# Set-up ahead of a token tower: x loaded first in 20 pieces, small loads and first y loads from ScalarE's queue, A's blocks in 7 loads

**Trace summary.** How to read it: one execution, slowest core, us unless ns; L and a number is a source line. 1 busy time by engine, 2 the same in 40 slices (tenths; PEclk the granted TensorE clock), 3 DMA queues, 4 the chain that set the end, 5 groups by cost and what they waited for, 6 DMA issues and landing times.

```text
span 2917.1 us, 98111 instructions
## 1 busy us (share of the span) xinstructions
PE 2728.7 (94%) x29427; PEld 2217.2 (76%) x29427; DVE 2688.8 (92%) x5344; ACT 2528.8 (87%) x6077; POOL 1930.1 (66%) x2168
## 2 busy tenths in 40 slices
PE   0999999999999999999999999999999969878887
PEld 0888888888888888888888888888888857754444
DVE  6999999999999999999999999999999974549998
ACT  0999999999999999999999999999999921219998
POOL 0787887878788787878878787887878720002333
PEclk9999999999999999999999999999999965559999
DMA  6000000000000000000000000000000000000000
GB/s 140 10 10 10 10 10 10 10 10 10 10 10 10 10 10 10 10 10 10 10 10 10 10 10 10 9 10 10 10 10 10 9 1 0 0 0 6 7 7 9
DMA packets 149453, 34.60 MB, mean 12 GB/s; under 512 B 147726, under 2 KB 148238, under 8 KB 148558
## 3 DMA queue, kind: packets, MB, share of 16 engines
q1 hardware_dynamic: 149436, 34.40, 6.2%
HBM read 9.94 MB, written 2.10 MB: 4 GB/s over the span
## 4 chain that ended last, share of the span: by engine, by line
PE 83%; issue 8%; DVE 3%; POOL 3%; DMA 1%; SPq 1%; ACT 0%; POOLq 0%; DVEq 0%; ACTq 0%
PE bank L1054 39%; PE bank L1070 27%; PE bank L1042 10%; POOL xs L477 2%; PE bank L1036 1%; DMA xs<-in_x 1%; PE bank L1160 1%; PE bank L1143 1%; PE bank L1148 1%; PE bank L1153 1%; DVE xs L870 1%; PE bank L1199 1%; PE bank L1139 1%; POOL xs L484 0%; SPq L368 0%
## 5 line engine op out<-in xcount | busy, mean ns | idle before, releaser
L418 POOL TENSOR_TENSOR ptlo<-pt,pthi 128x375 f16<-128x375 f32 x1640 | 1458.5, 899 | 475.2 <-ACT pthi L516 475.1
L1054 PE MATMUL bank<-ablklo,h0hi 125*128 125x150 f16 (+1 forms) x4920 | 1168.9, 238 | 0.0
L1054 PE MATMUL bank<-ablkhi,h0hi 125*128 125x150 f16 (+1 forms) x4920 | 1132.9, 241 | 0.9 <-DVE h0lo L748 0.9
L1054 PE MATMUL bank<-ablkhi,h0lo 125*128 125x150 f16 (+1 forms) x4920 | 1128.4, 239 | 0.0
L748 DVE SCALAR_TENSOR_TENSOR h0lo<-bank,h0hi 125x384 f16<-125x384 f32 x1640 | 903.5, 551 | 68.1 <-ACT h0hi L511 12.1
L516 ACT ACTIVATE pt<-bank 128x375 f32<-128x375 f32 x1640 | 803.2, 490 | 76.0 <-PE bank L1054 3.0
L511 ACT ACTIVATE h0hi<-bank 125x384 f16<-125x384 f32 x1640 | 828.9, 506 | 7.1 <-PE bank L1042 7.1
L516 ACT ACTIVATE pthi<-bank 128x375 f16<-128x375 f32 x1640 | 800.0, 488 | 0.0
L761 DVE SCALAR_TENSOR_TENSOR q<-bank,col,abar 128x375 f32<-128x375 f32 x1230 | 736.0, 598 | 1.0 <-PE bank L1070 0.9
L1042 PEld LDWEIGHTS bank<-w0b,yt 72*128 72x128 f16 x4920 | 400.1, 100 | 226.2 <-DMA yt<-ylo 67.4
L772 DVE TENSOR_REDUCE hbar<-q 128x750 f32 (+1 forms) x615 | 567.8, 923 | 0.2
(11 more groups left out here) (199 smaller groups left out, 2502.2 us busy)
## 6 DMA issues: line engine op xcount, KB each, us to landing
yt<-yhi SPq DMA_DIRECT2D x820, 8.8 KB
yt<-ylo SPq DMA_DIRECT2D x820, 8.8 KB
xs<-in_x SPq DMA_DIRECT2D x10, 720.7 KB, 20.6
xcur<-xs SPq DMA_DIRECT2D x205, 35.2 KB, 2.2
out<-xs SPq DMA_DIRECT2D x16, 128.0 KB, 2.0
ew<-in_ew SPq DMA_DIRECT2D x3, 512.0 KB
bn1row<-in_bn1t SPq DMA_DIRECT2D x1, 320.0 KB, 3.4
bn2row<-in_bn2t SPq DMA_DIRECT2D x1, 160.0 KB, 4.8
```

Of the source, the lines that this page charges most:

```text
L418: pool.tensor_tensor(ptlo[:, s % PBUF, :], pt[:, s % PBUF, :], pthi[:, s % PBUF, :], ALU.subtract)\
L1054: mm = pe.matmul(bank[2 + s % 2][:, c0:c0 + width], h[:, s % HBUF, b * C:(b + 1) * C], a[0:BLOCK, ABASE[b]:ABASE[b] + width], start=first, ...
```

**Old kernel.**

| What | Value |
|---|---|
| median of 3 runs | 2920.67 us (2919.9 to 2921.64) |
| the profiled execution's own time | 2919.32 us |
| its span in the profile | 2917.1 us |
| PE, DVE, ACT, POOL busy | 94%, 92%, 87%, 66% of the span |
| chain of waits, by engine | PE 83%, issue 8%, DVE 3%, POOL 3%, DMA 1%, SyncE's queue 1% |
| DMA in the first fortieth of the span | 60% busy, 140 GB/s; near 0 afterwards |
| x, 10 loads of 720.7 KB | median 20.6 us from issue to landing |
| the x columns of one iteration, SBUF to SBUF, 35.2 KB | median 2.2 us from issue to landing |

**Computes.**

```python
def layer(x, A, W, b, g, be, m, v, relu):     # x: (128, 64, 75, 3) at first
    x = einsum('btvc,co->btvo', x, W)
    x = einsum('uv,btvo->btuo', A, x)
    x = (x + b - m) * (g * rsqrt(v + EPS)) + be
    return maximum(x, 0) if relu else x
h = layer(layer(layer(x, ..., True), ..., True), ..., False).mean(axis=2)
h = h + attention(layernorm(h))               # 64 wide, causal, over 64 frames
h = h + experts(layernorm(h))                 # 8 experts, top 2, 64 -> 256 -> 64
```

**Patch.** x is loaded first on SyncE's queue, in 20 loads instead of 10. The small loads go out from ScalarE's queue. The first x columns of an iteration are copied as soon as the first x load has landed, and the first y product comes before the transpose of the weights. The loads for the later stages wait for that product. ScalarE splits y's high part right after its scale `sx` is known, and issues the first eight y loads itself; VectorE takes the low part and the copy of the transposed weights earlier in its chain. `ahi` and `alo` become halves of one tile, so that a piece of A is copied to both block matrices in one DMA: 7 instead of 14. The order of VectorE's work up to the reductions of x is unchanged.

```diff
@@ -51,7 +51,7 @@
 ITERS = -(-TOKENS // STEP)
 PADDED = ITERS * STEP
 XCOLS = 2 * CIN * HALF
-XLOADS = 10
+XLOADS = 20
 YFEATS = 4 * CIN + 2
 STACK = GROUPS // 2
 YUSED = YFEATS * STACK
@@ -145,10 +145,10 @@
         w0x = sb("w0x", [YFEATS, C], F16)
         w0b = sb("w0b", [YROWS, STACK * C], F16)
         ascaled = sb("ascaled", [V, V])
-        ahi = sb("ahi", [V, V], F16)
-        alo = sb("alo", [V, V], F16)
-        ablkhi = sb("ablkhi", [P, ACOLS], F16)
-        ablklo = sb("ablklo", [P, ACOLS], F16)
+        asplit = sb("asplit", [V, 2, V], F16)
+        ahi, alo = asplit[:, 0, :], asplit[:, 1, :]
+        ablk = sb("ablk", [P, 2, ACOLS], F16)
+        ablkhi, ablklo = ablk[:, 0, :], ablk[:, 1, :]
         vareps = sb("vareps", [P, 2 + C + D])
         root = sb("root", [P, 2 + C + D])
         newton = sb("newton", [P, 2 + C + D])
...
@@ -345,48 +346,44 @@
         LATE = [(causal, "causal"), (iota8, "iota8"), (w2, "w2"), (wq, "wq"), (wk, "wk"), (wv, "wv"), (wot, "wot"),
                 (wg, "wg"), (eb1, "eb1"), (ew2, "ew2"), (eb2, "eb2")]
 
+        per = PADDED * CIN // XLOADS
+
+        def load_y(eng, half, parts):
+
+            for k, part in parts:
+                eng.dma_start(yt[CIN * STACK * k:CIN * STACK * (k + 1), half * YPAD:half * YPAD + GROUP],
+                              part[half * CIN * HALF:(half + 1) * CIN * HALF, :]).then_inc(yt_in[half], 16)
+
+        high = ((0, yhi), (1, yhi))
+        low = ((2, ylo), (3, ylo))
+
         @block.sync
         def _(sp):
-            for t, name in SMALL:
-                sp.dma_start(t[:, :], dram[name]).then_inc(s_par, 16)
-            sp.dma_start(bn1row[:, :, :], dram["bn1t"].partition_broadcast(P)).then_inc(s_par, 16)
-            sp.dma_start(bn2row[:, :, :], dram["bn2t"].partition_broadcast(P)).then_inc(s_par, 16)
-            per = PADDED * CIN // XLOADS
             for n in range(XLOADS):
                 sp.dma_start(xs[0:V, n * per:(n + 1) * per], dram["x"][:, n * per:(n + 1) * per]).then_inc(x_in[n], 16)
+
+            def load_x(columns):
+
+                sp.dma_start(xcur[:, :], xs[0:V, columns]).then_inc(xcur_in, 16)
+
+            sp.wait_ge(x_in[0], 16)
+            load_x(slice(0, XCOLS))
+            sp.wait_ge(y_mm, 1)
+            load_x(slice(XCOLS, 2 * XCOLS))
             for t, name in LATE:
                 sp.dma_start(t[:, :], dram[name]).then_inc(s_late, 16)
             for k in range(2):
                 sp.dma_start(ew1[k * D:k * D + D, :], dram["ew1"]).then_inc(s_late, 16)
 
 
-            sp.wait_ge(s_asplit, 4)
+            sp.wait_ge(s_asplit, 3)
             for b in range(BLOCKS):
                 for row, rows, node, frame in SPANS[b]:
                     c0 = ABASE[b] + frame * V
-                    for dst, src in ((ablkhi, ahi), (ablklo, alo)):
-                        sp.dma_start(dst[row:row + rows, c0:c0 + V], src[node:node + rows, :]).then_inc(s_ablk, 16)
-
-            def load_y(half):
-
-                for k, part in enumerate((yhi, yhi, ylo, ylo)):
-                    sp.dma_start(yt[CIN * STACK * k:CIN * STACK * (k + 1), half * YPAD:half * YPAD + GROUP],
-                                 part[half * CIN * HALF:(half + 1) * CIN * HALF, :]).then_inc(yt_in[half], 16)
-
-            def load_x(columns):
-
-                sp.dma_start(xcur[:, :], xs[0:V, columns]).then_inc(xcur_in, 16)
-
-            sp.wait_ge(s_stat, 1)
-            load_x(slice(0, XCOLS))
+                    sp.dma_start(ablk[row:row + rows, :, c0:c0 + V], asplit[node:node + rows, :, :]).then_inc(s_ablk, 16)
             sp.wait_ge(s_w0x, 1)
             for r in range(STACK):
                 sp.dma_start(w0b[r:YUSED:STACK, r * C:(r + 1) * C], w0x[:, :]).then_inc(s_w0b, 16)
-            sp.wait_ge(y_mm, 1)
-            load_x(slice(XCOLS, 2 * XCOLS))
-            sp.wait_ge(y_split, 1)
-            load_y(0)
-            load_y(1)
 
             def iteration(i, more_x=True):
                 if more_x:
@@ -394,9 +391,9 @@
                     load_x(bass.ds(i * XCOLS + 2 * XCOLS, XCOLS))
                 sp.wait_ge(y_split, i + 2)
                 sp.wait_ge(l0_done, i * GROUPS + GROUPS // 2)
-                load_y(0)
+                load_y(sp, 0, high + low)
                 sp.wait_ge(l0_done, i * GROUPS + GROUPS)
-                load_y(1)
+                load_y(sp, 1, high + low)
 
             with sp.Fori(0, ITERS - 2) as i:
                 iteration(i)
@@ -524,10 +521,20 @@
                 act.activation(h1away[:, :], bank[4 + s % 2][:, 0:GROUP], ACT.Relu, bias=cols["beta1"])\
                    .then_inc(away_h1, 1)
 
+            for t, name in SMALL:
+                act.dma_start(t[:, :], dram[name]).then_inc(s_par, 16)
+            act.dma_start(bn1row[:, :, :], dram["bn1t"].partition_broadcast(P)).then_inc(s_par, 16)
+            act.dma_start(bn2row[:, :, :], dram["bn2t"].partition_broadcast(P)).then_inc(s_par, 16)
             act.wait_ge(s_var, 1)
             act.activation(root[:, :], vareps[:, :], ACT.Sqrt).then_inc(s_root, 1)
+            act.wait_ge(s_sx, 1)
+            y_high(0)
+            act.wait_ge(y_hi_done, 1)
+            load_y(act, 0, high)
+            act.wait_ge(y_split, 1)
+            load_y(act, 0, low)
+            load_y(act, 1, high + low)
             act.wait_ge(s_set, 1)
-            y_high(0)
             h0_high(0, 0)
             h0_high(1, 1)
             p_copy(0, 0)
@@ -621,8 +628,7 @@
 
             c = cols
             v.memset(ones[:, :], 1.0).then_inc(s_ones, 1)
-            v.memset(ablkhi[:, :], 0.0).then_inc(s_asplit, 1)
-            v.memset(ablklo[:, :], 0.0).then_inc(s_asplit, 1)
+            v.memset(ablk[:, :, :], 0.0).then_inc(s_asplit, 1)
             v.memset(w0b[:, :], 0.0).then_inc(s_asplit, 1)
             v.sem_inc(d_dve, 2)
             v.sem_inc(d_pool, PARTS)
...
@@ -686,14 +691,15 @@
             link(v.reciprocal(c["ipra"], c["pra"]))
             link(v.tensor_scalar(c["sa"], c["ipra"], ATOP, None, ALU.mult))
             link(v.tensor_scalar(ascaled[:, :], at32[:, :], c["sa"][0:V, :], None, ALU.mult))
-            link(v.tensor_copy(ahi[:, :], ascaled[:, :]))
-            v.tensor_tensor(alo[:, :], ascaled[:, :], ahi[:, :], ALU.subtract).then_inc(s_asplit, 1)
+            link(v.tensor_copy(ahi, ascaled[:, :]))
+            v.tensor_tensor(alo, ascaled[:, :], ahi, ALU.subtract).then_inc(s_asplit, 1)
 
             link(v.tensor_tensor(c["yb"], top[:, 0:1], top[:, 1:2], ALU.mult))
             link(v.tensor_scalar(c["yb"], c["yb"], SLACK, None, ALU.mult))
             power_of_two(c["pyb"], c["yb"])
             link(v.reciprocal(c["ipyb"], c["pyb"]))
-            link(v.tensor_scalar(c["sx"], c["ipyb"], YTOP, None, ALU.mult))
+            v.tensor_scalar(c["sx"], c["ipyb"], YTOP, None, ALU.mult).then_inc(s_sx, 1)
+            v.wait_ge(s_sx, 1)
             link(v.tensor_scalar(c["isx"], c["pyb"], 1.0 / YTOP, None, ALU.mult))
 
             link(v.scalar_tensor_tensor(c["bound"], c["wsum"], c["yb"], c["absb"], ALU.mult, ALU.add))
@@ -710,8 +716,13 @@
                 link(v.tensor_copy(w0cols[:, CIN * k:CIN * k + CIN], part[:, 0:CIN]))
             link(v.tensor_copy(w0cols[:, 12:13], w4hi[:, 3:4]))
             v.tensor_copy(w0cols[:, 13:14], w4lo[:, 3:4]).then_inc(s_w0c, 1)
+            v.wait_ge(y_hi_done, 1)
+            v.scalar_tensor_tensor(ylo[:, :], bank[6][0:XCOLS, 0:V], c["sx"][0:XCOLS, :], yhi[:, :],
+                                   ALU.mult, ALU.subtract).then_inc(y_split, 1)
 
             link(v.tensor_scalar(c["it"], c["pb"], 1.0 / HTOP, None, ALU.mult))
+            v.wait_ge(s_w0t, 1)
+            v.tensor_copy(w0x[:, :], bank[7][0:YFEATS, 0:C // 2].bitcast(F16)).then_inc(s_w0x, 1)
             link(v.tensor_scalar(c["isa"], c["pra"], 1.0 / ATOP, None, ALU.mult))
             link(v.tensor_tensor(c["rs"], c["it"], c["isa"], ALU.mult))
 
@@ -730,8 +741,6 @@
             link(v.tensor_scalar(c["beta1"], c["beta1"], c["k1"], PSCALE, ALU.mult, ALU.mult))
             link(v.tensor_scalar(c["nbeta1"], c["beta1"], -1.0, None, ALU.mult))
             link(v.tensor_scalar(c["z1"], c["pw"], 1.0 / (HTOP * PSCALE), None, ALU.mult))
-            v.wait_ge(s_w0t, 1)
-            v.tensor_copy(w0x[:, :], bank[7][0:YFEATS, 0:C // 2].bitcast(F16)).then_inc(s_w0x, 1)
             v.wait_ge(s_abar, 1)
             for k in range(FRAMES):
                 link(v.tensor_scalar(abar[:, k, :], bank[5][:, 0:V], 1.0 / V, c["z1"], ALU.mult, ALU.mult))
@@ -748,7 +757,6 @@
                 v.scalar_tensor_tensor(h0lo[:, s % HBUF, :], bank[s % 2][0:BLOCK, 0:BLOCKS * C], 0.0, h0hi[:, s % HBUF, :],
                                        ALU.max, ALU.subtract).then_inc(split_done, 1)
 
-            y_low(0)
             h0_low(0, 0)
             h0_low(1, 1)
             h0_low(2, 2)
@@ -1074,10 +1082,10 @@
             pe.wait_ge(s_ones, 1)
             pe.wait_ge(s_par, 16 * (len(SMALL) + 2))
```

(5 more changed lines are left out.)

**Forecast.** The tower was taken as TensorE's and unchanged, so the set-up decides: 12 + 1 - 10, about 3 us lost, or 6 us gained if queues share by bytes. A middle value gave 2921 us, range 2910 to 2932.

**Outcome.** New time over old: 1.0027, so close to no change.

| | Before | After |
|---|---|---|
| median of 13 runs each | 2920.73 us (2918.76 to 2924.68) | 2929.13 us (2927.15 to 2930.71) |
| ratio, 95% interval | | 1.0027 [1.0019, 1.0034] |
| profiled execution, its span | 2919.32, 2917.1 us | 2927.15, 2925.3 us |
| VectorE starts on the small loads | 9.29 us | 26.77 us |
| first reduction of x starts | 18.25 us | 35.72 us |

The change made the kernel slower by 8.4 us, 0.27% by the ratio. The spans differ by 8.2 us, and the tower's first product starts 8.4 us later: the whole difference has arisen by then, and the tower runs as before (from that product to the end of the span 2847.3 us before, 2847.1 after).

A forecast was written before the change was run, and what follows sets the result against it.

The forecast's parts named there:

- the slowest rival: Small loads in the set-up: each small row waits for a long x row, landing near 29 us; 2931 us in all.
- the tower would not change: From the first product at 69.82 us on: stays TensorE's, so the set-up's gain or loss is the whole difference.
- the work behind the maximum: SyncE's queue after the maximum: seven pieces of A and y on the other queue save about 10 us.
- 20 reductions cost 1 us more than 10: VectorE's reductions of x, ahead of the maximum: estimated 29.2 us instead of 28.1, 1 us lost.
- x landing earlier: Ahead of the maximum: x lands 3 to 4 us before 43.55, but VectorE idles only 0.71 us for it.
- the delay of the small loads: Start of the set-up: small loads share DMA engines with x; 12 us late, near 21 us instead of 9.29.
- turns load by load: DMA queues at the start: nine small loads each wait 1.7 us, landing near 21 us; about 3 us lost in sum.
- a share by bytes: DMA queues at the start: engines shared by bytes, small loads land near 12 us; 6 us gained in sum.
- turns row by row: DMA queues at the start: some 65 small rows per engine each wait for a long x row; near 29 us, 2931 us.
- a middle value: Whole kernel: 2921 us, taken between the ways of sharing DMA engines because no earlier row had two queues.

**Why the prediction was near, and which term was mis-sized.**

The main cause of the measured 2929.13 us, against 2920.73 before, is that the nine small loads landed at 26.77 us instead of 9.29, because their rows took turns with x's rows on the DMA engines, while VectorE, in the order of this kernel, waits for those loads before it reduces x. With x held back until they had landed, they were there at 7.96 us and the kernel took 2908.34 us.

The forecast was 2921 us, in effect no change, with 2910 to 2932 as its range. It missed by 8.1 us, about the whole of the loss. The measured time lies inside the range only because the range reached as far as the slowest rival, and a kernel slower by over 0.2%, as it came out, had been given the least chance, 0.30. That much was luck. The parts one by one:

- That the tower would not change, and the set-up's end be the whole difference, was right: the tower's first product starts 8.41 us later (78.23 less 69.82), the span is 8.2 us longer, the median 8.4.
- That the work behind the maximum would shrink by about 10 us was right: from GpSimd's start on the maximum to the first product it took 23.13 us before (46.69 to 69.82) and 12.91 after (65.32 to 78.23), 10.2 less. The limit has changed with it: before, SyncE's queue issued 14 pieces of A, the weight blocks and the y rows in a row; after, VectorE's chain of scales ends last. With the small loads first again on SyncE's queue and x in 10 loads, this part alone took the kernel to 2909.78 us against 2919.4.
- That 20 reductions cost 1 us more than 10 was right: from the first reduction of x to the small one that joins their results it was 28.1 us (18.25 to 46.39, with 0.71 of waiting) and is 29.3 (35.72 to 65.02, without any).
- That x landing earlier is worth next to nothing, because VectorE hardly waited for it, was right under VectorE's old order. x had landed by 38.7 us, when the x columns copied behind it started the first y product, instead of 43.55, somewhat more than the 3 to 4 us forecast. (The forecast's 3.39 us per load is a tenth of the last load's time from issue to landing; from the landing of the small loads to that of x, 9.29 to 43.55, it is 3.43, which changes nothing.) With the reductions put ahead of the batch norms, so that they follow x, the early x does count: 2911.15 us.
- The term that was mis-sized is the delay of the small loads. The prediction had three ways to share the engines: turns load by load (12 us late, 3 us lost in sum), a share by bytes (small loads near 12 us, 6 us gained), and, only as its strongest way to the slower side, turns row by row (near 29 us, 2931 us in all). As no row before had two queues, it took a middle value. Measured were 17.47 us: with 1.16 for the reductions and 10.22 gained behind the maximum, 17.47 + 1.16 - 10.22 is 8.41 us lost, the measured difference. The turns go row by row. From 10 to 14 us, SyncE's queue moved 211 packets, 174 of them long rows of x, and ScalarE's 212, the one 0.86 MB, the other hardly any bytes. With x in half as many rows of twice the length, and the same number of loads and bytes, it was 100 to 100, the small loads landed at 48.33 us, and the kernel took 2950.8 us; with turns load by load or a share by bytes they would have landed near 27 us again.

The Trainium skill (DMA: Bandwidth & Descriptors, Queues, rings and completion order) says that each DMA engine goes round the queues that have work, a packet at a time; the equal counts, 211 to 212, agree with it. The same section of the Trainium skill gives 9 to 17 descriptors as typical of a packet. Here a turn was one row, as a packet of the other queue started within 20 ns of the end of 643 of 645 long rows, and the measurement decides.

The same page of the Trainium skill (Issuing engines are not separate DMA queues) says that issuing from two engines saves only the time of issuing. The traces agree: the first load of x was issued at 0.73 us instead of 4.90, while from 10 to 14 us the engines moved 215 GB/s with two queues and 221 before with one.

What stays open is why, with x in rows of twice the length, the engines also moved fewer bytes in all, 179 GB/s against 215 in the same stretch, so that the small loads landed some 10 us later than expected. The turns with tiny rows are one possible reason, x's split into 45 and 30 partitions another.

**What to carry to other kernels.**

Loads from a second queue did not run past a bulk transfer here: nearly every small row waited for a long one, so a load of 128 rows cost 2.5 to 3.5 us beside it whether it had 1.5 KB or 320 KB: what counted was rows, not bytes. Put loads that something waits for ahead of the bulk (in the same queue, or with the bulk held until they have landed: 2909.78 and 2908.34 us, against 2929.13), or let the consumer begin with what arrives first (2911.15 us). And before a transfer is moved forward, look at whether its consumer waits for it at all: 0.71 us of waiting was all that an earlier x could give under the old order.

**What the runs showed of the hardware that was not expected.**

- Two loads of 2.5 KB took a median of 12.7 us from issue to landing beside x, and 1.7 us with x held back, from the same queue.
- With x held back, the last small load, of 160 KB, landed 3.3 us after its issue; in SyncE's queue with x right behind it, it took 4.8 to 4.9 us, and beside x on the other queue 21.9 us.
- Rows of 9,840 bytes, x split into 45 and 30 partitions and in turns with tiny rows, moved 179 GB/s; on one queue and not split by partitions, in the same stretch of the kernel before, rows as long moved 221 GB/s. Rows of 4,920 bytes moved 215 GB/s in turns with tiny rows and 223 without. Why the first differ so much is not shown.
